# Early expansion in a DTW and feed-forward kernel: the last two row tiles staged as one tile each, instead of as a pair in the feed-forward

**Profile.** One profiled execution on the slowest core, in us unless ns is written; L12 is line 12 of the kernel. 1 busy time (PEld: TensorE's weight loads), 2 busy tenths in 40 slices (PEclk: granted clock), 3 DMA queues, 4 the chain that ended last, 5 costly groups with the idle time before them and its releaser, 6 DMA issues.

```text
span 1408.8 us, 20495 instructions
## 1 busy us (share of the span) xinstructions
PE 903.0 (64%) x4228; PEld 641.9 (46%) x4230; DVE 1262.0 (90%) x9585; ACT 598.0 (42%) x899; POOL 189.2 (13%) x224
## 2 busy tenths in 40 slices
PE   6979998827634433331021354565567999999998
PEld 4844433403211112320010243554454888888886
DVE  7899999999999999999999999999963888686673
ACT  4645554324223332121011177475672565565553
POOL 6200000000000000000000001011011344344432
PEclk9999999968866676566555567687678999999999
DMA  8458664545468887545210147679476010010000
GB/s 319 64 114 161 111 141 85 126 68 126 77 138 237 218 228 183 78 101 202 76 35 20 41 105 176 173 175 215 115 174 147 16 49 28 31 60 31 31 28 34
DMA packets 199102, 159.62 MB, mean 113 GB/s; under 512 B 149152, under 2 KB 154272, under 8 KB 195904
## 3 DMA queue, kind: packets, MB, share of 16 engines
q1 hardware_dynamic: 171728, 73.61, 24.9%
q0 software_dynamic: 8048, 42.49, 13.0%
q10 hardware_dynamic: 19200, 42.21, 8.9%
HBM read 80.84 MB, written 52.28 MB: 94 GB/s over the span
## 4 chain that ended last, share of the span: by engine, by line
DVE 65%; PE 24%; ACT 4%; DMA 3%; issue 2%; POOL 2%; SPq 0%; POOLq 0%; ACTq 0%; DVEq 0%
DVE rrow L1154 19%; PE ps L1035 17%; DVE reg_b L1191 12%; DVE rrow L1150 11%; DVE reg_b L1195 8%; DVE reg_b L1158 5%; DVE reg_b L1162 5%; DVE mrow L1147 4%; PE ps L1017 2%; PE ps L995 1%; PE ps L887 1%; DMA reg_a<-reg_b 1%; DMA count_scratch<-cnt 1%; PE ps L1027 1%; DMA reg_b<-count_scratch 1%
## 5 line engine op out<-in xcount | busy, mean ns | idle before, releaser
L1191 DVE TENSOR_TENSOR_SCAN reg_b<-reg_b 128x33 fp8e4<-128x33 bf16 x1120 | 324.5, 290 | 1.9
L1154 DVE TENSOR_TENSOR_SCAN rrow<-mrow,rrow,reg_b 128x33 f32<-128x33 f32 x1120 | 319.8, 286 | 0.0
L899 PE MATMUL ps<-reg_a,reg_b 128*128 128x512 f32 x448 | 214.4, 623 | 18.6 <-ACT reg_b L639 17.8
L1147 DVE TENSOR_TENSOR mrow<-rrow 128x32 f32<-128x32 f32 x1120 | 215.6, 193 | 1.0 <-DVE reg_b L1162 0.3
L1195 DVE STREAM_SHUFFLE reg_b<-reg_b 128x1 bf16<-128x1 bf16 x1120 | 169.3, 151 | 0.0
L1150 DVE STREAM_SHUFFLE rrow<-rrow 128x1 f32<-128x1 f32 x1120 | 169.0, 151 | 0.0
L993 PE MATMUL ps<-reg_b,identb 128*128 128x128 f16 (+1 forms) x18 | 5.1, 283 | 230.6 <-ACT reg_b L755 230.6
L899 PEld LDWEIGHTS ps<-reg_a,reg_b 128*128 128x128 f32 x448 | 83.8, 197 | 115.0 <-issue 96.4
L652 ACT ACTIVATE reg_b<-reg_b,magic 128x2048 bf16<-128x2048 f16 (+1 forms) x18 | 35.2, 1957 | 225.7 <-DVEq L1146 211.2
L1158 DVE TENSOR_TENSOR reg_b<-rrow 128x64 fp8e5<-128x64 f32 x560 | 113.0, 202 | 0.0
L1162 DVE TENSOR_TENSOR reg_b<-mrow,rrow 128x64 fp8e5<-128x64 f32 x560 | 112.9, 202 | 0.0
(11 more groups left out here) (158 smaller groups left out, 2175.2 us busy)
## 6 DMA issues: line engine op xcount, KB each, us to landing
reg_b<-in_ctx SPq DMA_DIRECT2D x16, 1024.0 KB, 8.8
d_scratch<-reg_b ACTq DMA_DIRECT2D x64, 256.0 KB, 4.7
part_scratch<-halves ACTq DMA_DIRECT2D x32, 512.0 KB, 5.8
slot<-part_scratch POOLq DMA_DIRECT2D x16, 1024.0 KB, 11.5
reg_b<-d_scratch SPq DMA_DIRECT2D x56, 256.0 KB, 7.4
reg_a<-etmp POOLq DMA_DIRECT2D x12, 1024.0 KB, 7.5
reg_a<-reg_b POOLq DMA_DIRECT2D x12, 1024.0 KB, 9.3
choice_scratch<-reg_b ACTq DMA_DIRECT2D x16, 528.0 KB, 5.6
```

The lines of the kernel that those rows point to most:

```text
L899: pe.matmul(ps[q % 4][:, :], ctxT[n % 2][:, k, P * b:P * b + P], xnT[:, k, N * b + C * h:N * b + C * h + C], start=(k == 0), stop=False)
L1147: dve.tensor_tensor(mrow[:, r, 0:W], rrow[:, (r - 1) % RR, 1:W + 1], rrow[:, (r - 1) % RR, 0:W], ALU.min).then_inc(dve_step, 1)
L1154: dve.tensor_tensor_scan(rrow[:, r, 1:W + 2], mrow[:, r, :], dring[:, k % 2, t % TB, :], rrow[:, r, 0:1], ALU.min, ALU.add).then_inc(dve_s ...
L1191: dve.tensor_tensor_scan(ring_out[:, t % RING, 1:W + 2], choice[:, t % RING, :], ring[:, (t + 1) % RING, 1:W + 2], ring[:, (t + 1) % RING, ...
```

**Old kernel.**

| | before |
|---|---|
| median of 3 runs (lowest to highest) | 1412.04 us (1410.99 to 1412.12) |
| profiled execution: time, span | 1410.51 us, 1408.8 us |
| VectorE busy | 1262.0 us (90%) |
| TensorE busy | 903.0 us (64%) |
| ScalarE busy | 598.0 us (42%) |
| mean granted TensorE clock | 0.802 |
| chain that ended last, by engine | DVE 65%, PE 24%, ACT 4%, DMA 3% |

**Task.**

```python
def _align_one(small, large):                     # small = ctx (1024 x 512), large = layernorm(x)
    D = _pairwise_euclidean(small, large)
    R = _dtw_cost(D)                              # forward recurrence
    i_idx, j_idx, valid = _backtrack(R, T_small, T_large)
    contrib = small[i_idx] * valid[:, None].astype(small.dtype)
    return jnp.zeros((T_large, d), dtype=small.dtype).at[j_idx].add(contrib)

# for each of 4 batches
x = x + align(ctx_1024, _layernorm(x))
# feed-forward: token shift of h = layernorm(x)
r = sigmoid((mu_r * h + (1 - mu_r) * h_prev) @ W_r.T)
k = (mu_k * h + (1 - mu_k) * h_prev) @ W_k.T
x = x + r * (square(relu(k)) @ W_v.T)
```

**Change tried.** Rows 128 to 255 become an early stage of their own, of one tile to a unit (units 12 to 15, one for each batch), and only rows 0 to 127 stay in the feed-forward, with 2 products to a token tile. Blocks 11 to 4 keep one unit each; blocks 3, 2, 1 and 0 now have two units each, where before blocks 3 to 0 had one. Units 12 and 13 go through ScalarE and the accumulating DMAs as the others do; units 14 and 15 are added by VectorE from PSUM after the backward recurrence. The first tile of the next unit's `pm` is now made while ScalarE waits for the count sums of the block. Half of the last reload of counts is issued by ScalarE, the last accumulating DMA no longer waits for it, `busy(10, 5)` becomes `busy(5, 5)`, and in the first part of the kernel `first_deviation` is issued earlier in its loop.

```diff
--- before.py
+++ after.py
@@ -52,12 +52,17 @@
 WPREP = {14: range(0, 4), 15: range(4, 8), 16: range(8, 12)}
 
 UC = 2
-STAGES = tuple(range(N // P - UC, -1, -UC))
-UNITS = [(c, b) for c in STAGES for b in range(B)]
+
+STAGES = ((6, 2), (4, 2), (2, 2), (1, 1), (0, 1))
+UNITS = [(s, b) for s in range(len(STAGES)) for b in range(B)]
 EARLY = len(UNITS) - B
-STAGE_BLOCK = [P * c // TB for c in STAGES]
-
-UNITS_AT = {STAGE_BLOCK[u // B] - 1 - u % B: [u] for u in range(EARLY)}
+TILES = [STAGES[s][1] for s, b in UNITS]
+MATS = [sum(TILES[:u]) for u in range(EARLY + 1)]
+STAGE_BLOCK = [P * c // TB for c, n in STAGES]
+
+UNITS_AT = {11: (0,), 10: (1,), 9: (2,), 8: (3,), 7: (4,), 6: (5,), 5: (6,), 4: (7,), 3: (8, 9), 2: (10, 11), 1: (12, 13),
+            0: (14, 15)}
+DIRECT = 2
 BUILD_AFTER = {0: 1, 2: 2, 6: 3}
 EBANK = (2, 3, 6, 7)
 
@@ -311,6 +316,12 @@
             o = 2 * B * (n - 1) + B * h + b
             return d_written[o % 4], 16 * (o // 4 + 1)
 
+        def skewed(stage, b):
+
+            c, n = STAGES[stage]
+            return bass.AP(cnt_scr.tensor, SEG * b * NT + SKEW * (SEG - 1) + P * c + 1,
+                           [[NT - SKEW, SEG], [P * NT - 1, 2], [1, P * n]])
+
         LATE = P + SKEW * SEG // 2
 
         def rows_needed(k):
@@ -431,10 +442,8 @@
                     sp.wait_ge(cnt_written[0], 16 * ((i + 1) // 2))
                     if stage:
                         sp.wait_ge(path_in_psum, stage)
-                    for b in range(B):
-                        src = bass.AP(cnt_scr.tensor, SEG * b * NT + SKEW * (SEG - 1) + P * STAGES[stage] + 1,
-                                      [[NT - SKEW, SEG], [P * NT - 1, 2], [1, P * UC]])
-                        sp.dma_start(cun[SEG * b:SEG * b + SEG], src).then_inc(cun_loaded, 16)
+                    for b in range(B if stage < len(STAGES) - 1 else B // 2):
+                        sp.dma_start(cun[SEG * b:SEG * b + SEG, :, 0:P * STAGES[stage][1]], skewed(stage, b)).then_inc(cun_loaded, 16)
             for g in range(FG):
                 sp.wait_ge(y_ready, FT * (g + 1))
                 sp.dma_start(out_h[g], acc[:, FT * g:FT * g + FT]).then_inc(y_written, 16)
@@ -519,13 +528,14 @@
             pool.sem_inc(zero_ready, 1)
 
             def load_parts(u):
-                c, b = UNITS[u]
+                s, b = UNITS[u]
+                c, n = STAGES[s]
 
                 if u >= EARLY + 2:
                     pool.wait_ge(exp_in_psum, JT * (u - EARLY - 1))
                 elif u >= 2:
                     pool.wait_ge(early_in_psum, JT * (u - 1))
-                pool.dma_start(parts[u % 2], part_scr[c:c + UC, :, b].rearrange("i p q c -> p i q c"))\
+                pool.dma_start(parts[u % 2][:, 0:n], part_scr[c:c + n, :, b].rearrange("i p q c -> p i q c"))\
                   .then_inc(parts_loaded[u % 2], 16)
 
             for a in range(4):
@@ -534,7 +544,7 @@
             pool.wait_ge(choice_mapped, NBLK - 2)
             load_parts(0)
             load_parts(1)
-            for u in range(EARLY):
+            for u in range(EARLY - DIRECT):
                 if u >= 1:
                     load_parts(u + 1)
                 tile = JT * UNITS[u][1]
@@ -544,12 +554,10 @@
                     pool.wait_ge(early_taken, JT * u + 4 * h + 4)
                     if u:
                         pool.wait_ge(early_added[h], 16 * u)
-                    if u == EARLY - 1:
-
-                        pool.wait_ge(cun_loaded, 16 * B * len(STAGES))
                     pool.dma_start(acc[:, tile + 4 * h:tile + 4 * h + 4], estage[h],
                                    accum_op=ALU.add).then_inc(early_added[h], 16)
-            load_parts(EARLY + 1)
+            for u in range(EARLY - DIRECT + 1, EARLY + 2):
+                load_parts(u)
 
             def low_mix(g, m, dst):
                 for h in range(2):
@@ -666,11 +674,11 @@
             take_rows(0)
             row_squares(0)
             for g in range(1, JT):
+                if g + 2 < JT:
+                    first_deviation(g + 2)
                 column_terms(g - 1)
                 if g >= 2:
                     level_out(g - 2)
-                if g + 2 < JT:
-                    first_deviation(g + 2)
                 take_level(g)
             column_terms(JT - 1)
             level_out(JT - 2)
@@ -738,7 +746,7 @@
                     after(act.activation(dist, dist, ACT.Relu, bias=path[:, 1, i, b:b + 1]))
                 else:
                     act.activation(pm[u % 2][:, i], dist, ACT.Relu, bias=one[:, 0:1], scale=-1.0).then_inc(pm_ready, 1)
-                    act.wait_ge(pm_ready, UC * u + i + 1)
+                    act.wait_ge(pm_ready, MATS[u] + i + 1)
 
             def take_early(u, m):
                 q = JT * u + m
@@ -753,6 +761,14 @@
                 if i >= 2:
                     act.wait_ge(cnt_in_psum, i - 1)
                 act.activation(hist[:, k % 2, 0:n], ring_bytes[:, at:at + n, 1:W + 1], ACT.Copy).then_inc(hist_ready, 1)
+                units = UNITS_AT.get(k, ())
+                if units and units[0] % B < B - 1:
+
+                    u = units[0]
+                    if u:
+                        act.wait_ge(early_in_psum, JT * u)
+                    for step in range(3):
+                        path_part(u + 1, 0, step)
                 act.wait_ge(cnt_in_psum, i + 1)
                 if i:
                     act.wait_ge(cnt_rounded, i)
@@ -764,13 +780,16 @@
                 act.wait_ge(cnt_taken, i + 1)
                 act.activation(cnt[:, k % 2, :, 0:n], cmid[:, :, 0:n], ACT.Identity, bias=magic[:, 1:2])\
                     .then_inc(cnt_rounded, 1)
-                for u in UNITS_AT.get(k, ()):
-                    if u % B < B - 1 and u:
+                for u in units:
+                    first = 1 if u == units[0] else 0
+                    more = 3 * (TILES[u + 1] - first) if u % B < B - 1 else 0
+                    if more and not first:
                         act.wait_ge(early_in_psum, JT * u)
                     for m in range(JT):
-                        take_early(u, m)
-                        if u % B < B - 1 and m < 3 * UC:
-                            path_part(u + 1, m // 3, m % 3)
+                        if u < EARLY - DIRECT:
+                            take_early(u, m)
+                        if m < more:
+                            path_part(u + 1, first + m // 3, m % 3)
                 if k in STAGE_BLOCK[:-1]:
                     stage = STAGE_BLOCK.index(k)
                     act.wait_ge(path_in_psum, 1 + stage)
@@ -778,8 +797,16 @@
                                          .rearrange("p (q i b) -> p q i b", q=2, i=UC), ACT.Copy))
                     if stage:
                         act.wait_ge(early_in_psum, JT * (B * stage - 1))
-                    for step in range(3 * UC):
+                    for step in range(3 * STAGES[stage][1]):
                         path_part(B * stage, step // 3, step % 3)
+
+
+            for a in range(2):
+                act.wait_ge(cnt_written[a], 16 * (NBLK // 2))
+            act.wait_ge(path_in_psum, len(STAGES) - 1)
+            for b in range(B // 2, B):
+                act.dma_start(cun[SEG * b:SEG * b + SEG, :, 0:P * TILES[-1]], skewed(len(STAGES) - 1, b))\
+                    .then_inc(cun_loaded, 16)
 
             def deviation(g):
                 act.wait_ge(stats2_ready, g + 1)
@@ -955,9 +982,9 @@
                 pe.wait_ge(cun_loaded, 16 * B * (stage + 1))
                 if stage:
 
-                    pe.wait_ge(dist_step, 4 * B * (stage - 1) * UC // 2 + stage)
+                    pe.wait_ge(dist_step, stage + 2 * MATS[B * (stage - 1)])
                 for q in range(2):
-                    for i in range(UC):
+                    for i in range(STAGES[stage][1]):
                         dst = ps[4][:, (UC * q + i) * B:(UC * q + i + 1) * B]
                         rows = [cun[:, a, P * i:P * i + P] for a in range(2)]
                         if stage == len(STAGES) - 1:
@@ -968,18 +995,17 @@
                 last.then_inc(path_in_psum, 1)
 
             def early_expand(u):
-                c, b = UNITS[u]
-                pe.wait_ge(pm_ready, UC * (u + 1))
+                pe.wait_ge(pm_ready, MATS[u + 1])
                 pe.wait_ge(parts_loaded[u % 2], 16 * (u // 2 + 1))
                 for m in range(JT):
                     q = JT * u + m
                     if q >= 4:
                         pe.wait_ge(early_taken, q - 3)
                     dst = ps[EBANK[m % 4]][:, :]
-                    for i in range(UC):
+                    for i in range(TILES[u]):
                         for h in range(2):
                             last = pe.matmul(dst, pm[u % 2][:, i, P * m:P * m + P], parts[u % 2][:, i, h],
-                                             start=(i == 0 and h == 0), stop=(i == UC - 1 and h == 1))
+                                             start=(i == 0 and h == 0), stop=(i == TILES[u] - 1 and h == 1))
```

(31 more changed lines are left out.)

**Outcome.** Run time went up by 0.76%.

| | before | after |
|---|---|---|
| median of 3 runs (lowest to highest) | 1412.04 us | 1420.85 us (1420.47 to 1421.24) |
| profiled execution: time, span | 1410.51, 1408.8 us | 1421.24, 1418.5 us |
| ScalarE busy | 598.0 us (42%) | 619.3 us (44%) |
| VectorE busy | 1262.0 us (90%) | 1262.7 us (89%) |

The changed kernel is slower: ratio of after to before 1.0076, with a 95% interval of 1.0041 to 1.0111, so by less than 1%. Forecast were 1422 us and slower.

The account below looks back on a forecast made before the run. TensorE was taken to bound the feed-forward and ScalarE the path before it. Terms: 31 - 7 - 12 = 12 us slower, less 1 or 2 at block 4; 1422 us expected, range 1407 to 1434, chance of slower 0.75.

Parts of the forecast that it names:

- ScalarE, not the recurrence, sets the end of this phase: Before the last history: ScalarE is 7 us behind VectorE's steps, which end at 1045.65, so the history starts at 1052.73.
- Two units in a block run into each other's accumulation: Block 3: unit 9's copies need unit 8's accumulation, 7.5 us after its issue, a stall of about 6 us; same in block 1.
- The size of the three blocks: Blocks 3, 2 and 1 take 31, 31 and 24 us, 86 against 54.6, so the last history comes some 31 us later.
- The step that failed: Block 2 ends with a new stage of counts, waited for as in block 4 (14.4 us), so it takes about 31 us.
- back-to-back work: Kernel before, block 3 to block 0: ScalarE takes 54.6 us of work without pauses.
- The term that was mis-sized: Block 4: a shorter stage, as the earlier pm work thins the transfers there, takes off 1 or 2 us.
- The feed-forward: Feed-forward loop, bound by TensorE: 4 products fewer to a pair, 0.9 us, so 12 us off for 14 pairs.
- The start of the feed-forward: Feed-forward's start: no 3.4 us wait for the last accumulating DMA, and some 4 us more from builds, 7 us off.
- The halved builds and the later second build: Start of the feed-forward: these bring some 4 us of the 7 us gain there.
- The 16 adds of the two units that VectorE takes from PSUM: After the recurrence: the adds of units 14 and 15 lie in the 25 us in which VectorE waits for the path.

**Why the prediction was right, and where its terms were off.**

The forecast was 1422 us, slower, and the kernel took 1420.85 us against 1412.04. The main cause: two units in each of the last blocks hold ScalarE up for 34.9 us more (54.6 to 89.5 us for blocks 3 to 1, from the start of block 3's history to the start of block 0's, the last), while all gains of the change together are 24 us (6.4 in block 4, 7.1 between the last history and the feed-forward's first product with its weights, 10.4 from there to the end). That leaves 11 us; the traces differ by 9.7, with 1.3 us before block 4 that are not laid to the change.

- **ScalarE, not the recurrence, sets the end of this phase: right.** Before, the last history started 7.1 us after VectorE had ended its steps; with the change 33.3 us after. The Trainium skill, "PSUM — Partial Sum Buffer", section "Engine vs sequencer instructions", says that ScalarE's queue is strictly first in, first out. The trace agrees: VectorE has ended its steps for the history of block 0 at 1046.6 us, and the history starts at 1079.9, directly behind the last copy of the unit before it.
- **Two units in a block run into each other's accumulation: right.** The prediction put a stall of 6 us on ScalarE, since the second unit's copies need the staging buffer that a DMA still reads. The changed kernel's trace shows 7.2 us in block 3, 5.8 and 3.8 in block 2, 5.5 and 0.4 in block 1, 22.6 in all. With these transfers cut to a quarter (and three quarters of the sums left out) the waits were 5.3 us and the blocks 15.0 us shorter, and the kernel took 1405.7 us. That run also halved the landing of the other loads (12.5 to 6.8 us for 1024 KB of parts), so the 15 us are those of lighter transfers as a whole and not of the buffer alone.
- **The size of the three blocks: 31 us more were forecast, 34.9 came.** Block by block, 31, 31 and 24 us were forecast and 33.4, 31.7 and 24.4 measured.
- **The step that failed: block 2 does not wait for its new stage of counts.** The prediction gave that block its length by such a wait, after block 4's 14.4 us. In the trace the path is there when the copies end (ScalarE copies it at 1051.70 us with no idle time before it), and TensorE makes it at 1049.96 without a pause behind its last product, though the counts were reloaded from 1036.0 on. What lengthens the block beside its own work are 9.6 us of waits for accumulations, and in the kernel with these transfers cut to a quarter the wait for the path was 0.2 us. That the length came out right for this block (31 us forecast, 31.7 measured) was luck: the forecast left out its stalls and put a wait that did not come in their place.
- **The rest is ScalarE's own work.** The prediction called the 54.6 us of before back-to-back work; 11.7 of them were waits for count sums. In blocks 3 to 1 ScalarE is busy 62.9 us instead of 40.4, 24 copies and three tiles of pm more. That is 22.6 us of work and 22.6 us of waits; against them stand some 10 us of waits for the count sums (11.7 down to 1.6), now filled by pm steps: 35 us. With the quarter-size accumulations, and with the steps that make pm working on 256 columns instead of 1024 as well, the blocks took 63.4 us, 11.1 less than the 74.5 with the small accumulations alone. 18 steps outside the wait for the counts had shrunk by 0.65 us each, so by 11.7. So what ScalarE does there is paid nearly in full.
- **The term that was mis-sized: block 4.** 1 or 2 us were forecast, and 6.4 measured. The order of the pm steps alone, put into the kernel before, made block 4 29.5 us instead of 36.2 and the kernel 1401.4 us instead of 1410.9. In that kernel the write of the counts landed after 4.0 us instead of 6.4, and their reload took 7.9 us to TensorE's first product for the path instead of 12.2. The mechanism that fits is that ScalarE ends unit 6 earlier, so its second accumulation and the load behind it are issued at 956.8 us instead of 962.0 and are further along when the counts are written at 969; the reload is then issued from 973.5 us on, ahead of the next 1024 KB accumulation at 976.9, where before its four parts, at 975.1 to 979.1, went out beside that accumulation at 976.8 and the load behind it. Only the order of the steps was varied, not this collision by itself.
- **The feed-forward: right in kind, 12 us forecast, 10.4 measured.** In the kernel before with one context tile there and nothing else changed, 305.6 us lay between the first product with the weights and the end, against 316.2; the changed kernel has 305.8. Of the other traces one with two tiles also has 316.2 us there, two with one tile have 305.7, and a third has 307.4, with a granted clock of 0.69 in 10 us near its start. For the 56 products dropped in the loop that is 0.19 us each, where the prediction had put 0.22.
- **The start of the feed-forward: 7 us forecast, 7.1 measured.** The last wait for an accumulation went from 3.4 us to none (0.52 us for ScalarE's square root in its place). The halved builds and the later second build were forecast to bring the other 4 us and were not tried by themselves; from the copy of the path to the first product with the weights it took 13.9 us instead of 21.9. The 16 adds of the two units that VectorE takes from PSUM lie in its wait, as forecast, but not quite to their end: the path is copied 19.0 us after the last history, against 18.0 before, since TensorE makes it behind the products of unit 15, which waited 2.3 us for their parts and then took 5.5 us at a granted clock of 0.69.

So the change holds a gain and a loss that were not tied together. The order of the pm steps alone gives 1401.4 us; the early stage of one-tile units on top of it takes more from ScalarE than the feed-forward gives back. Even with all four one-tile units added by VectorE, which spares ScalarE their copies, the kernel takes 1407.4 us, 3.6 us less than the least that was expected of it.

**What to carry to other kernels.**

Before work is moved from a full engine into another phase, find out which engine of that phase others wait for near its end, and count what the move puts onto that engine's queue; here 10.4 us came off the feed-forward and 35 us were added on ScalarE, whose 42% busy over the whole span said nothing about blocks 3 to 1, where it was busy for 40.4 of 54.6 us. Two units that share a staging buffer and follow each other directly pay up to the landing time of the DMA that empties it (waits of 5.5 to 7.2 us here, for a landing after 7.2). One way out is to give the product to an idle engine that adds it straight from PSUM: doing so for two more units took block 1 from 24.4 to 13.3 us. Keeping the two units apart by that time is another, which was not tried here. When a change bundles a new order of steps with a move of work, time the two apart.

**What the hardware showed that was not expected.**

- In blocks 3 to 1 of the changed kernel an accumulating DMA from SBUF to SBUF of 1024 KB landed after 7.2 us (median) for the first half of a unit and 11.1 for the second, and after 3.3 us when it was cut to 256 KB. The Trainium skill, "DMA: Bandwidth & Descriptors", section "Anatomy of one DMA — SWDGE (gpsimd) path", fits a DMA issued by GpSimd with 2.0 us and 436 bytes for each ns; by an estimate from that page 1024 KB would take 4.4 us and 256 KB 2.6. The traces show more for both, and they decide. Other transfers are under way at the same time here, and these add to their target; which of the two makes them longer was not tried.
- A small transfer behind large ones is slow: 64 KB of counts took 6.4 us to be written in block 4 of the kernel before, and 4.0 us when the large ones had been issued 5 us earlier. The write of the last counts took 5.8 us in the changed kernel and 1.7 us when two more units were added by VectorE and had no accumulating DMAs.
- Shortening one kind of transfer sped up another that was not touched: the 1024 KB loads of parts landed after 6.8 us instead of 12.5 once the accumulations were a quarter as large.
